# Recommender tower on one core: pair products cut into six chunks by when their factors are known, gathered sums in the third snapshot, layer 2 per tile, another load order

## The edit

The pairs are still in six chunks, but sorted anew: chunk 0 of the first 16 fields; chunk 1 of pairs of early gathered fields with each other and with these; chunks 2 and 3 of small fields alone; chunk 4 mixed; chunk 5 of all pairs with the last three gathered fields. The steps go by halves of the samples first, by tiles of 128 in the second half (16 steps where there were 14). There are three snapshots (after groups 3, 5, 7); the turned gathered parts are written into rows 96 to 125 of the third one, so that a side with both kinds of factors needs one selecting matmul there. The gather of the last tile is waited for in two pieces (7 and 3 tables). VectorE runs each group's four splitting steps behind its sums, and `mask_picked(3)` stands ahead of `sum_rows(4, 0)`, not behind it. ScalarE sums the first gathered tile behind the first snapshot, not ahead of it. Layer 2 is finished per tile, between the steps of layer 1, in one bank, with the bias added by a matmul of one row (`bias_layer2`) in place of an addition by VectorE. Tables are loaded with one transfer for each half of a group (one to four for each table before), in an order with each chunk's weights between the tables. The matmuls without use have other places and numbers.

```diff
-RANGES = [(0, 256), (256, 384), (384, 512)]
-FINISH = [(0, 256), (256, 512)]
-SNAP_AFTER = [3, 5, 6, 7]
-PICKS = [(0, 0, 256), (0, 256, 512), (1, 0, 256), (2, 256, 512), (3, 0, 256), (2, 0, 256), (4, 0, 256),
-         (3, 256, 384), (1, 256, 384), (3, 384, 512), (1, 384, 512), (5, 0, 256), (4, 256, 512), (5, 256, 512)]
-PIECES = [2, 2, 1, 2, 2, 2, 2, 2]
+SNAP_AFTER = [3, 5, 7]
+LATE = 3
+EARLY_SB, MID_SS, LAST_SS, MIXED, LATE_B = 1, 2, 3, 4, 5
+PICKS = [(0, 0, 256), (0, 256, 512), (EARLY_SB, 0, 128), (MID_SS, 0, 256), (MID_SS, 256, 512), (EARLY_SB, 128, 256),
+         (LAST_SS, 0, 256), (MIXED, 0, 256), (LATE_B, 0, 256), (LAST_SS, 256, 512),
+         (EARLY_SB, 256, 384), (MIXED, 256, 384), (LATE_B, 256, 384),
+         (EARLY_SB, 384, 512), (MIXED, 384, 512), (LATE_B, 384, 512)]
+FINISH = [(0, 256), (256, 384), (384, 512)]
+TURNS = [(0, 2), (1, 5), (2, None), (3, None), (3, None)]
...
+    chunks = [ss[0], with_b[:P], ss[1][:P], rest_ss[:P], rest_ss[P:] + rest_sb, late]
+    needs = [0, 0, 1, 2, 2, 2]
...
+                    fields = fields_of(g, h)
+                    a, b = col0[fields[0]] * D, col0[fields[-1] + 1] * D
+                    sp.dma_start(table[:, a:b], tables[:, a:b]).then_inc(table_in[g][h], 16)
...
+            load_table(2)
+            load_table(3)
+            sp.dma_start(select[:, :, :, :], select_c).then_inc(select_in, 16)
+            load_w1(0)
+            load_dense(0)
+            load_table(4)
+            load_w1(EARLY_SB)
+            load_table(5)
+            load_w1(MID_SS)
+            load_table(6)
+            load_table(7)
+            load_w1(LAST_SS)
...
-                nc.scalar.copy(stack_b[:, a:b], turned(r)[0:KB, 0:b - a]).then_inc(big_stacked, 1)
+                nc.scalar.copy(stack[B_AT:KALL, NSNAP - 1, t * P:(t + 1) * P], turned(r)).then_inc(big_stacked, 1)
...
             def finish(t):
-                nc.vector.tensor_tensor(h2[:, t, :], L2_BANKS[t][:, 0:N2], tail[:, 0, :], ALU.add).then_inc(h2_made, 1)
-                dve.wait_ge(h2_made, t + 1)
-                nc.vector.scalar_tensor_tensor(h2_w3[:, t, :], h2[:, t, :], 0.0, tail[:, 1, :], ALU.max, ALU.mult,
+                nc.vector.scalar_tensor_tensor(h2_w3[:, t, :], PICK[:, 0:N2], 0.0, w3_all[:, :], ALU.max, ALU.mult,
                                                accum_out=y[:, t:t + 1]).then_inc(y_made, 1)
...
+            for step in range(4):
+                split_sums(3, step)
+            mask_picked(3)
             sum_rows(4, 0)
-            mask_picked(3)
+            multiply(0)
+            multiply(1)
             sum_rows(4, 1)
...
+            mask_picked(7)
+            for k in range(5, 10): multiply(k)      (written out in the program)
+            sum_big(2)
+            for step in range(4):
+                split_big(2, step)
+            multiply(10)
+            finish(0)
...
+            multiply(13)
+            multiply(14)
+            finish(2)
+            sum_big(4)
+            for step in range(4):
+                split_big(4, step)
+            multiply(15)
+            finish(3)
...
+            def bias_layer2(t):
+                if t == 0:
+                    pe.wait_ge(b2_in, 16)
+                    pe.wait_ge(ones_made, 1)
+                    pe.wait_ge(masked_made, NG)
+                else:
+                    pe.wait_ge(y_made, t)
+                nc.tensor.matmul(PICK[:, 0:N2], ones_row[:, :], b2_row[:, :], start=True, stop=False)
...
             select_pairs(0)
             select_pairs(1)
+            warm_low(3)
+            layer1(0)
             pick(4)
+            layer1(1)
+            add_up(4)
             turn_big(0)
...
+            layer1(9)
             select_pairs(10)
             select_pairs(11)
+            bias_layer2(0)
+            layer2(0)
+            layer1(10)
             select_pairs(12)
+            bias_layer2(1)
+            layer2(1)
+            layer1(11)
+            layer1(12)
+            turn_big(3)
+            bias_layer2(2)
+            layer2(2)
             select_pairs(13)
+            select_pairs(14)
+            bias_layer2(3)
+            layer1(13)
+            layer1(14)
+            turn_big(4)
+            select_pairs(15)
+            layer1(15)
+            layer2(3)
-            for n in range(4):
-                layer2(n)
```

More of the change, by code:

```diff
@@ L74, in plan @@
         known.append(next(s for s, last in enumerate(SNAP_AFTER) if g <= last))
[L75 to L91, removed]
+    early = nb - LATE
+    ss = [[(("s", i), ("s", j)) for j in range(ns) for i in range(j) if known[j] == s] for s in range(len(SNAP_AFTER))]
+    sb = [[(("s", i), ("b", j)) for i in range(ns) for j in range(early) if known[i] == s]
+          for s in range(len(SNAP_AFTER))]
+    bb = [(("b", i), ("b", j)) for j in range(early) for i in range(j)]
+    late = [(("s", i), ("b", j)) for i in range(ns) for j in range(early, nb)]
+    late += [(("b", i), ("b", j)) for j in range(early, nb) for i in range(j)]
+    with_b = bb + sb[0]
+    rest_ss = ss[1][P:] + ss[2]
+    rest_sb = with_b[P:] + sb[1] + sb[2]
+    chunks = [ss[0], with_b[:P], ss[1][:P], rest_ss[:P], rest_ss[P:] + rest_sb, late]
+    assert all(len(c) <= P for c in chunks)
+    needs = [0, 0, 1, 2, 2, 2]
     return small, big, cols, groups, chunks, needs
@@ L99, in dense_rows, with build @@
     return {0: (0, room), len(chunks) - 1: (room, DENSE)}
[L102 to L114, removed]
+def build(nc, rows, idx_big, ids_small, ids_col, shifts_c, pattern_c, tables, big_tables, dense, w1, w2, vectors, bias2,
+          weight3, ident_c, group_c, add_c, select_c, out):
     f32, bf16, i32 = mybir.dt.float32, mybir.dt.bfloat16, mybir.dt.int32
@@ L120, in build @@
     small, big, cols, groups, chunks, needs = plan(rows)
-    NS, NBIG, NG, NCH = len(small), len(big), len(groups), len(chunks)
+    NS, NBIG, NG, NCH, NSNAP = len(small), len(big), len(groups), len(chunks), len(SNAP_AFTER)
     KS, KB = PARTS * NS, PARTS * NBIG
+    KALL = B_AT + KB
+    EARLY = NBIG - LATE
+    assert KS <= B_AT and KALL <= P
     col0 = [sum(cols[:f]) for f in range(NS + 1)]
-    uses = selectors(chunks, NS, NBIG)
-    with_big = [any(b[0] == "b" for _, b in chunk) for chunk in chunks]
+    kinds = [[{pair[side][0] for pair in chunk} for side in (0, 1)] for chunk in chunks]
+    with_big = ["b" in ks[1] for ks in kinds]
     assert all(b - a <= HALF for _, a, b in PICKS)
@@ L222, in build @@
         selected, factor_copied, z_made = sem("selected"), sem("factor_copied"), sem("z_made")
-        l1_done, h1_made, l2_done, h2_made, y_made = (
-            sem("l1_done"), sem("h1_made"), sem("l2_done"), sem("h2_made"), sem("y_made"))
-        tail_in = sem("tail_in")
+        l1_done, h1_made, l2_done, y_made = sem("l1_done"), sem("h1_made"), sem("l2_done"), sem("y_made")
         block = ctx.enter_context(nc.Block())
[L229 to L235, removed]
         def fields_of(g, h):
@@ L250, in factors, with turned, turns_before, bigs @@
             return SEL[k % 2][:, 0:b - a], SEL[k % 2][:, HALF:HALF + b - a]
+        def turned(r):
+            k = TURNS[r][1]
+            return (STACK if k is None else SEL[k % 2])[0:KB, 0:P]
+        def turns_before(k):
+            _, a, b = PICKS[k]
+            done = sum(1 for t, _ in TURNS if t * P < b)
+            return done - 1 if b == B and PICKS[k][0] != LATE_B else done
+        def bigs(r):
+            t = TURNS[r][0]
+            if t < TILES - 1:
+                return 0, NBIG
+            return (0, EARLY) if r == TILES - 1 else (EARLY, NBIG)
         @block.sync
@@ L327, in snap @@
             def snap(s):
+                if s == 0:
+                    act.wait_ge(stack_zeroed, 1)
                 act.wait_ge(stacked, SNAP_AFTER[s] + 1)
-                nc.scalar.copy(stack_s[:, s, :], STACK[0:KS, :]).then_inc(snapped, 1)
+                nc.scalar.copy(stack[0:KS, s, :], STACK[0:KS, :]).then_inc(snapped, 1)
             def copy_factor(k):
@@ L392, in _ @@
             copy_factor(1)
-            sum_big(1, 0)
-            sum_big(1, 1)
+            sum_big(0)
             copy_turned(0)
@@ L397, in _ @@
             snap(1)
-            for n in range(3, 6):
-                copy_factor(n)
+            copy_factor(3)
+            copy_factor(4)
+            sum_big(1)
+            copy_turned(1)
+            copy_factor(5)
             snap(2)
             copy_factor(6)
-            copy_turned(1)
-            snap(3)
             copy_factor(7)
             copy_factor(8)
+            copy_factor(9)
+            for n in range(NB1):
+                relu1(0, n)
             copy_turned(2)
-            for n in range(9, 13):
-                copy_factor(n)
-            for n in range(4):
-                relu1(0, n)
-            copy_factor(13)
-            for n in range(4):
-                relu1(1, n)
+            copy_factor(10)
+            copy_factor(11)
+            copy_factor(12)
+            for n in range(NB1):
```

(186 more changed lines are left out.)

273 lines of the change are left out of this document (105 added, 168 removed).

## What the kernel has to compute

```python
e = jnp.stack([tbl_f[ids[:, f]] for f in range(39)], axis=1)      # 512 x 39 x 64
s = jnp.sum(e, axis=-1)
z = s[:, _ROW] * s[:, _COL]                                       # 741 pairs, upper triangle
h = jnp.concatenate([z, dense_ctx], axis=1)                       # 757 columns
h = jnp.maximum(h @ W_top1 + b_top1, 0.0)                         # 757 x 512
h = jnp.maximum(h @ W_top2 + b_top2, 0.0)                         # 512 x 256
y = h @ W_top3                                                    # 256 x 1
```

## The kernel as it stood

| | before |
|---|---|
| median of 3 runs | 83.05 us (82.56 to 83.80) |
| the profiled execution, its own time | 83.19 us |
| its span in the trace | 81.4 us |
| TensorE matmul busy | 66.5 us (82%), 298 instructions |
| VectorE busy | 45.0 us (55%) |
| ScalarE busy | 35.2 us (43%) |
| GpSimd busy | 38.2 us (47%) |
| transfers | 14.12 MB, mean 173 GB/s |
| the chain that ended last | TensorE 53%, queue of SyncE 21%, transfers 15% |

### Profiler output for the unedited kernel

How to read it: one execution, slowest core, us unless ns; L and a number is a source line. 1 busy time by engine, 2 the same in 40 slices (tenths; PEclk the granted TensorE clock), 3 DMA queues, 4 the chain that set the end, 5 groups by cost and what they waited for, 6 DMA issues and landing times.

```text
span 81.4 us, 1030 instructions
## 1 busy us (share of the span) xinstructions
PE 66.5 (82%) x298; PEld 35.8 (44%) x298; DVE 45.0 (55%) x105; ACT 35.2 (43%) x93; POOL 38.2 (47%) x44
## 2 busy tenths in 40 slices
PE   0005778999999995299999999999999999999910
PEld 0001111211212231157833756855697878888800
DVE  2078579698991213959962989968311402034440
ACT  0324999998699550059103250033221381800000
POOL 1087867877778778677787787740000000000000
PEclk9999999999999999956999999999999999999999
DMA  1799999999999999999999410110000000000000
GB/s 30 212 292 326 334 341 321 339 382 381 315 276 215 219 330 343 336 338 339 294 319 388 135 44 16 32 30 2 0 0 8 0 0 0 0 0 0 0 0 1
DMA packets 11790, 14.12 MB, mean 173 GB/s; under 512 B 2467, under 2 KB 9123, under 8 KB 11786
## 3 DMA queue, kind: packets, MB, share of 16 engines
q1 hardware_dynamic: 9850, 12.44, 47.9%
q0 software_dynamic: 1280, 1.31, 6.9%
q10 hardware_dynamic: 656, 0.32, 1.7%
HBM read 14.06 MB, written 0.00 MB: 173 GB/s over the span
## 4 chain that ended last, share of the span: by engine, by line
PE 53%; SPq 21%; DMA 15%; issue 4%; DVE 2%; DVEq 0%
PE bank L714 28%; SPq L259 17%; DMA table<-in_small_tables 15%; PE bank L731 9%; PE bank L684 7%; PE bank L640 3%; PE bank L664 2%; PE bank L651 2%; PE bank L638 2%; PE bank L635 1%; DVE masked L478 1%; SPq L271 1%; SPq L270 1%; PE bank L694 1%; DVE h L516 1%
## 5 line engine op out<-in xcount | busy, mean ns | idle before, releaser
L302 POOL DMA_INDIRECT rows_b<-in_big_table,idx x40 | 38.0, 950 | 15.5 <-issue 11.9
L714 PE MATMUL bank<-z,w_s 128*128 128x256 f32 (+2 forms) x112 | 24.5, 362 | 0.0
L448 DVE TENSOR_REDUCE row_sum<-table 128x20 f32<-128x1280 f32 (+3 forms) x16 | 20.2, 1273 | 4.8 <-DMA table<-in_small_tables 4.6
L714 PEld LDWEIGHTS bank<-z,w_s 128*128 128x128 f32 (+1 forms) x112 | 18.8, 194 | 3.3 <-issue 0.5
L319 ACT ACTIVATE onehot<-bank 128x1024 bf16<-128x1024 f32 (+1 forms) x15 | 14.6, 1016 | 3.8 <-PE bank L614 3.8
L614 PE MATMUL bank<-bit_b,pattern 32*128 32x512 bf16 x29 | 8.0, 603 | 8.6 <-DMA pattern<-in_pattern 6.6
L485 DVE TENSOR_TENSOR z<-factor,bank 128x256 f32<-128x256 f32 (+3 forms) x14 | 5.4, 384 | 11.6 <-ACT factor L339 11.5
L635 PE MATMUL bank<-bit_b,ident 128*128 128x512 bf16 x26 | 9.5, 483 | 0.0
L339 ACT COPY factor<-bank 128x256 f32<-128x256 f32 (+3 forms) x14 | 4.8, 342 | 8.2 <-PE bank L684 8.0
L478 DVE TENSOR_TENSOR masked<-bank,col_mask 128x512 bf16<-128x512 f32 (+2 forms) x8 | 5.5, 687 | 4.8 <-PE bank L651 4.7
L614 PEld LDWEIGHTS bank<-bit_b,pattern 32*128 32x128 bf16 x29 | 1.4, 99 | 15.2 <-ACT onehot L319 7.7
(11 more groups left out here) (38 smaller groups left out, 41.4 us busy)
## 6 DMA issues: line engine op xcount, KB each, us to landing
table<-in_small_tables SPq DMA_DIRECT2D x30, 160.0 KB, 5.2
table<-in_small_tables SPq DMA_DIRECT2D x20, 128.0 KB, 3.5
w_s<-in_w SPq DMA_DIRECT2D x6, 256.0 KB, 7.7
table<-in_small_tables SPq DMA_DIRECT2D x4, 320.0 KB, 5.2
rows_b<-in_big_table,idx POOLq DMA_INDIRECT x40, 4.6
ids_s<-in_ids_small SPq DMA_DIRECT2D x2, 256.0 KB, 3.9
w_s<-in_w SPq DMA_DIRECT2D x1, 512.0 KB
select<-in_select SPq DMA_DIRECT2D x1, 348.0 KB
```

Of the source, the lines that this page charges most:

```text
L302: nc.gpsimd.indirect_dma_start(rows_b[:, t, f, :], None, big_tables[f], bass.IndirectOffsetOnAxis(ap=idx[:, k:k + 1], axis=0)).then_inc(ga ...
L448: nc.vector.tensor_reduce(row_sum[:, a:b], src, AX.X, ALU.add).then_inc(rows_summed, 1)
L714: w = nc.tensor.matmul(low[n][:, a:b], w1_s[0:rows_c, c, n * P:(n + 1) * P], z[0:rows_c, c, a:b], start=k == 0, stop=k in last_pick, skip_ ...
```

## Expected

VectorE's order was taken to bind up to the first snapshot, TensorE from the last; -6 us earlier against added TensorE work and gaps gave +1.8, near 0.5 with overlap: no real change, 83.5 us, 80.5 to 86.5.

## Measured

New time over old: 1.064, so slower.

| | before | after |
|---|---|---|
| median | 83.25 us (4 runs) | 88.41 us (88.11 to 88.43, 4 runs) |
| ratio | | 1.064, 95% interval 1.056 to 1.072 |
| span of the profiled execution | 81.4 us | 86.6 us |
| end of the first snapshot | 35.03 us | 31.26 us |
| end of the second snapshot | 46.63 us | 45.05 us |

The change makes the kernel 6.4% slower. The medians are of all executions, the ratio compares the fast ones alone (83.05 us for the kernel before), and the profiled execution of the kernel before was a slow one, with a granted clock of 0.87 of full between its first two snapshots and a span of 81.4 us where later fast ones have 80.3 to 81.0.

A forecast was written before the change was run, and what follows sets the result against it.

The forecast's parts named there:

- the first snapshot and the last one come about 6 us earlier: Up to the last snapshot: waiting and gathered sums leave the first snapshot's way; last one ends near 50.5 us, 6 us earlier.
- some 20 us: VectorE from group 3's mask to the last: some 18 us of its own work, two more microseconds waiting for turned tiles.
- 4.6 us of layer 1: TensorE behind the last snapshot: some 2.5 more units of 256 columns left over, 1.82 us each, 4.6 us.
- 0.7 us for smaller tiles: TensorE behind the last snapshot: tiles of 128 columns cost 1.09 us against 0.91, four more of them 0.7 us.
- The four bias matmuls, put at 1.7 us: TensorE behind the last snapshot: about 0.43 us each, two of the 32 parts of 6.92 us, 1.7 us.
- TensorE idle for 1.7 us around the last turn, copy, selection and product: At the end, these follow each other with TensorE idle, about 1.7 us.
- for 0.3 us elsewhere: Behind the last snapshot: small gaps elsewhere on TensorE, entered in the sum as 0.3 us.
- The step from +1.8 us to near +0.5: Whole sum: +1.8 us if every gap is real, near 0.5 if TensorE's fillers and gaps overlap as they did before.
- The strongest way to slower: Tables land later than VectorE wants, the middle stretch keeps its old end: about 87 us; slower in all had 0.33.

## Afterwards

### Why the prediction was wrong

The main cause: in the kernel before, TensorE ran from the end of the second snapshot (the copy of the picked sums out of PSUM behind group 5) to its last matmul in 30.9 us with 0.1 us of idle time, and the change lengthened that stretch to 39.2 us with things that are not layer 1. Idle time rose from 0.1 to 4.5 us; four bias matmuls (layer 2's bias as a matmul of one row, one for each tile) took 2.8 us that weren't there; fillers (matmuls whose results are not used) took 2.4 us for 0.6, layer 2 itself 7.9 for 7.1 (times of different lines overlap, so busy time grew by 3.8 us only). Layer 1, which I thought the burden, was busy for 18.9 us there and 18.6 before. The stretch begins only 1.6 us sooner.

How far experiments show this: leaving out the bias matmuls gave 2.9 us. Three edits (layer 2 last with the bias added by VectorE, the last tile's gathered sums turned by TensorE once and not in two pieces, and no fillers ahead of group 3's pick) brought 88.41 us to 83.89 when made together, 1.6% above the kernel before; alone they gave 1.6, 1.5 and 2.0 us, each within about 1% of the whole time. The first two shorten the stretch, and the third lets it begin sooner. It is no undoing, since the kernel before had more fillers ahead of that pick, where VectorE was still waiting for a table. With all three the stretch is still 5.0 us longer than before, 4.1 us of that idle, and no run took that away.

One rival for that rest stands untried: when the gathered sums are made. In the kernel before, VectorE sums the rows of the third and the fourth tile at 51.88 and 55.50 us:

```profile
51.88 0.81 DVE L490 TENSOR_REDUCE sum_b<-rows_b 128x10 f32<-128x640 f32 x1
...
55.50 0.82 DVE L490 TENSOR_REDUCE sum_b<-rows_b 128x10 f32<-128x640 f32 x1 [0.23 <-DMA rows_b<-in_big_table,idx]
```

In the changed kernel these sums stand behind more products in VectorE's order, and start at 60.82 and 71.39 us (the fourth tile's first piece):

```profile
60.82 0.81 DVE L478 TENSOR_REDUCE sum_b<-rows_b 128x10 f32<-128x640 f32 x1
...
71.39 0.62 DVE L478 TENSOR_REDUCE sum_b<-rows_b 128x7 f32<-128x448 f32 x1
```

VectorE was idle for 2.4 and 1.5 us in the 5 us ahead of 60.82 us, while the third tile's gather had been issued by 40.6 us. TensorE then waited for the turns' parts, 1.3 us in the changed kernel and 1.8 us with the three edits; in the kernel before it waited for none.

Point by point, of a forecast of no real change, 83.5 us (80.5 to 86.5), against 88.41:

- The step that the first snapshot and the last one come about 6 us earlier failed, and it is the largest miss of the sum: they came 3.8 and 2.9 us earlier. The mechanism was there (the mask of group 3 moved ahead of a sum that waited for its table), but I looked at VectorE and ScalarE alone and left out TensorE's order ahead of the pick: five fillers at about 0.5 us each stood before it, and VectorE waited 3.76 us for the pick. Without those five the kernel took 86.41 us, 2.0 less, and the mask came 2.1 us sooner. From that mask to the last one VectorE took 23.2 us, where I had counted on some 20 us: it waited 2.8 us for picks and 2.2 us for ScalarE's copies.
- The step that 4.6 us of layer 1 and 0.7 us for smaller tiles are added behind the last snapshot was too large: layer 1 took 14.7 us there for 11.5, so 3.2 in place of 5.3. But the last snapshot was the wrong mark to count from: behind the second one layer 1 had nearly the same left in both kernels. A run with chunk 3 (pairs of small fields) taken from the second snapshot and its steps moved up won 1.0 us at most.
- The four bias matmuls, put at 1.7 us: their kind of cost was right, the size too small. They were busy for 2.8 us, and 2.9 us (within about 1% of the whole time) came back when they were left out. I had taken two of layer 2's 32 parts at their mean spacing of 0.22 us; each pair stood apart in the timeline, at 0.69 us a pair.
- TensorE idle for 1.7 us around the last turn, copy, selection and product, and for 0.3 us elsewhere. The first term nearly held: the gaps were 1.3 us, and turning once, with the last selection ahead of the second last layer 1 step, gave 1.5 us. The second was far too small: the wait for layer 2's one bank (1.1 us), for VectorE's splits of gathered parts (0.7 us) and for a product (0.4 us) make the idle time 3.5 us behind the last snapshot.
- The step from +1.8 us to near +0.5, if TensorE's fillers and gaps overlap as before, was a discount that should not have been made, though +1.8 falls short as well. Before, TensorE had no gaps to overlap: behind the last snapshot it was idle for 0.04 us, four steps of 128 samples included. So smaller steps alone are not shown to be what opened the gaps.
- Two things weren't in the sum and nearly cancel: layer 2 in four pieces was busy for 0.85 us more, and the output's transfer landed 1.1 us sooner.

The strongest way to slower that I named (tables landing later than VectorE wants them) was not it: VectorE waited 1.6 us for tables in all, 4.6 before. Larger transfers moved 377 GB/s between 3 and 26 us, for 315 before.

Still open: the last 1.6% (about 1.3 us) with the three edits, and with it the 4.1 us of idle time in the stretch. The price of deferring layer 1 steps isn't measured either, as one of the two moved steps still ran behind the last adding matmul, and the last snapshot itself came 1.0 us later.

### What to carry to other kernels

Where one engine is full from some point to the end, find that point first and price every new instruction on it from there, bias by a one-row matmul included: here it took 426 ns an instruction, one with 128 rows 390. Splitting the last work into smaller pieces pays only if the next piece's selection, copy and product can run during this one; here one turn too many at the very end cost about 1.5 us. Fillers are free only where they hold up nothing that another engine waits for: ahead of a pick that VectorE waits for, five of them cost 2 us.

### What the runs showed of the hardware

- A float32 matmul's time didn't follow its contracted rows. TensorE's groups by form in the changed kernel (partitions and elements, count, busy us, mean ns):

```profile
L738 PE MATMUL bank<-w_s,h 128*128 128x256 f32 x32 | 7.9, 390 | 0.0
L729 PE MATMUL bank<-b_row,ones_row 1*128 1x256 f32 x8 | 2.8, 426 | 1.1 <-DVE h_w L508 1.1
```

  One row took 426 ns, 128 rows 390. The Trainium skill, "TensorE: Matmul & The Clock Gate", section "Why this matters for your kernels", says that a single matmul of 32 rows takes the time of one of 128; this trace agrees, down to one row.
- The granted clock in the records doesn't show which of TensorE's two levels (1.2 and 2.4 GHz) is in force. It reads 1.00 in every stretch of the changed kernel, yet three fillers of 512 columns in a row took 1.49 us from 30.38 us on and 0.81 us from 32.16 us on, near half. Nor did the change of level follow the fillers: three fillers in a row took 0.82 us at 28.09 us already in the kernel before, with 16 fillers ahead of group 3's pick; 0.81 us at 32.16 us in the changed kernel with five; and 0.81 us at 29.73 us without these five. From 22 us to the change the engine waited for 0.33 us at most at a time in all three.
- With one transfer of mostly 512 or 640 KB for half a group, in place of two to four of 128 to 320 KB, the packets went from 11,790 to 6,374 and the rate between 3 and 26 us from 315 to 377 GB/s, up to 423 in a slice. The order of the loads changed too, so no run shows the size alone. The Trainium skill, "DMA: Bandwidth & Descriptors", section "Bandwidth", says that large transfers come nearer to the peak; this trace agrees.
- The output's transfer of 2 KB landed 2.5 us after its issue in the kernel before and 1.4 us after in all seven traces of the changed kernel and its variants. Why wasn't tried.
